# Products of the low part last, and four slots in place of five for the raw chunks of two graph layers

**Profile.** One profiled execution on the slowest core, in us unless ns is written; L12 is line 12 of the kernel. 1 busy time (PEld: TensorE's weight loads), 2 busy tenths in 40 slices (PEclk: granted clock), 3 DMA queues, 4 the chain that ended last, 5 costly groups with the idle time before them and its releaser, 6 DMA issues.

```text
span 1163.3 us, 14976 instructions
## 1 busy us (share of the span) xinstructions
PE 1158.0 (100%) x5375; PEld 964.5 (83%) x5375; DVE 993.6 (85%) x921; ACT 628.6 (54%) x846; POOL 60.0 (5%) x109
## 2 busy tenths in 40 slices
PE   9999999999999999999999999999999999999998
PEld 7888888888888888888888888888888888888887
DVE  8998877888778788888988889787999889889987
ACT  6656655565565543454454544545676666565331
POOL 1000000000000000000000000000000000000000
PEclk9999999999999999999999999999999999999999
DMA  7599888888898869898998998989999999998550
GB/s 271 173 361 329 323 308 316 310 301 314 312 338 297 313 206 326 314 318 306 308 335 304 321 330 309 331 302 364 394 373 377 358 379 356 353 391 309 216 183 36
DMA packets 101161, 359.64 MB, mean 309 GB/s; under 512 B 11168, under 2 KB 12000, under 8 KB 101088
## 3 DMA queue, kind: packets, MB, share of 16 engines
q1 hardware_dynamic: 88032, 312.78, 74.5%
q0 software_dynamic: 12768, 45.65, 11.0%
q10 hardware_dynamic: 288, 0.26, 0.1%
HBM read 303.04 MB, written 55.61 MB: 308 GB/s over the span
## 4 chain that ended last, share of the span: by engine, by line
PE 98%; DVE 1%; ACT 0%; DMA 0%; issue 0%; DVEq 0%; ACTq 0%
PE main L1353 31%; PE main L1355 31%; PE main L1354 31%; PE made L1355 1%; PE made L1353 1%; PE made L1354 1%; PE made L1466 1%; PE turned L1402 0%; PE made L1380 0%; DMA x_all<-x_rows 0%; DVE stats L910 0%; ACT x_all L676 0%; PE made L1387 0%; DVE g_lo L906 0%; DVE h_head L906 0%
## 5 line engine op out<-in xcount | busy, mean ns | idle before, releaser
L1355 PE MATMUL main<-lo,g_hi 128*128 128x512 f32 x1280 | 498.3, 389 | 0.0
L1353 PE MATMUL main<-hi,g_hi 128*128 128x512 f32 x1196 | 468.0, 391 | 0.0
L1354 PE MATMUL main<-hi,g_lo 128*128 128x512 f32 x1196 | 465.5, 389 | 0.0
L787 ACT ACTIVATE hi<-raw 128x1024 fp32r<-128x1024 f32 x256 | 271.0, 1060 | 279.0 <-PE main L1355 218.1
L906 DVE TENSOR_TENSOR lo<-raw,hi 128x1024 fp32r<-128x1024 f32 x256 | 312.8, 1222 | 121.2 <-PE main L1355 118.0
L1355 PEld LDWEIGHTS main<-lo,g_hi 128*128 128x128 f32 x1280 | 240.2, 188 | 50.1
L1353 PEld LDWEIGHTS main<-hi,g_hi 128*128 128x128 f32 x1196 | 224.5, 188 | 47.4 <-ACT hi L787 0.4
L1354 PEld LDWEIGHTS main<-hi,g_lo 128*128 128x128 f32 x1196 | 224.6, 188 | 45.4
L985 DVE SCALAR_TENSOR_TENSOR acc<-raw,acc 128x1024 f32<-128x1024 f32 x120 | 146.1, 1217 | 0.9
L1353 PE MATMUL main<-hi_last,g_hi 128*128 128x512 f32 x336 | 130.9, 390 | 0.0
L1354 PE MATMUL main<-hi_last,g_lo 128*128 128x512 f32 x336 | 130.7, 389 | 0.0
(11 more groups left out here) (174 smaller groups left out, 1097.9 us busy)
## 6 DMA issues: line engine op xcount, KB each, us to landing
raw<-adj_t SPq DMA_DIRECT2D x280, 512.0 KB, 5.9
rows_late<-adj_rows SPq DMA_DIRECT2D x64, 512.0 KB, 8.2
inc_mem<-made SPq DMA_DIRECT2D x46, 512.0 KB, 6.6
nat<-adj_rows SPq DMA_DIRECT2D x32, 512.0 KB, 5.8
xblk<-adj_rows SPq DMA_DIRECT2D x32, 512.0 KB, 5.6
h_old<-h_mem POOLq DMA_DIRECT2D x28, 512.0 KB, 6.9
raw_first<-inc_mem SPq DMA_DIRECT2D x22, 512.0 KB, 6.6
raw_first<-adj_t SPq DMA_DIRECT2D x22, 512.0 KB, 6.3
```

The lines of the kernel that those rows point to most:

```text
L787: nc.scalar.activation(hi_at(n), raw_at(n), ACT.Copy).then_inc(hi_ready, 1)
L1353: nc.tensor.matmul(dest, stationary[HI], moving[HI], start=start, stop=False)
L1354: nc.tensor.matmul(dest, stationary[LO], moving[HI], start=False, stop=False)
L1355: return nc.tensor.matmul(dest, stationary[HI], moving[LO], start=False, stop=stop)
```

**Timings so far.**

- median of three runs: 1165.06 us (1164.74 to 1165.12)
- the profiled execution's own time: 1165.1 us
- its span in the profile: 1163.3 us
- TensorE products (PE): 1158.0 us busy
- TensorE weight loads (PEld): 964.5 us busy
- VectorE (DVE): 993.6 us busy
- ScalarE (ACT): 628.6 us busy
- DMA: 359.64 MB, mean 309 GB/s

**Reference program.**

```python
h = relu(layernorm(x))
for W in (W1, W2):                       # two graph layers
    h = relu(concat([h, adj @ h], axis=1) @ W)
x = x + h
h = relu(layernorm(x))                   # the hypergraph layer
mask = (adj > 0).astype(float32)
head = mask / max(sqrt(sum(mask * mask, axis=-1)), 1e-12)
inc = adj + head
x = x + (inc @ h) / sum(inc, axis=-1)
```

**Patch.** The twelve products of a chunk are put in another order: for both halves of the features and both k-tiles first the eight products that read the high part, then the four that read the low part. The wait for the low part moves from ahead of the twelve to ahead of the last four. The ring of raw chunks in the graph layers goes from five slots to four; the tensor keeps its five, as the third layer still uses slots 1 to 4. The third layer's pair 2, in slots 3 and 4, waits for the low part of the last graph chunk instead of the one before it.

```diff
-RING, HI_RING, LO_RING = 5, 3, 2
+RING, HI_RING, LO_RING = 4, 3, 2
...
-        raw = sb("raw", [P, RING, CW])
+        raw = sb("raw", [P, RING + 1, CW])
...
-                load_chunk(2 * i - 2)
-                if 2 * i - 1 < RING:
-                    load_chunk(2 * i - 1)
+                for n in range(2 * i - 2, min(2 * i, RING)):
+                    load_chunk(n)
...
                 elif i == 2:
-                    sp.wait_ge(lo_ready, 2 * CHUNKS - 1)
+                    sp.wait_ge(lo_ready, 2 * CHUNKS)
...
-            def chunk_products(q, c, parts, begins, ends):
-
+            def chunk_products(q, c, parts, begins, ends, low):
...
+                def g_of(m, f, s):
+                    return m[layer_of(q) % 2][:, c * CT + s, f * P:(f + 1) * P]
+
+                columns = [[part[:, s * BW:(s + 1) * BW] for s in range(CT)] for part in parts]
                 for f in range(K):
                     for s in range(CT):
-                        g = [m[layer_of(q) % 2][:, c * CT + s, f * P:(f + 1) * P] for m in (g_hi, g_lo)]
-                        ins = three(main[:, q % 2, f, :], g, [part[:, s * BW:(s + 1) * BW] for part in parts],
-                                    begins and s == 0, ends[f] and s == CT - 1)
+                        nc.tensor.matmul(main[:, q % 2, f, :], g_of(g_hi, f, s), columns[HI][s],
+                                         start=begins and s == 0, stop=False)
+                        nc.tensor.matmul(main[:, q % 2, f, :], g_of(g_lo, f, s), columns[HI][s],
+                                         start=False, stop=False)
+                pe.wait_ge(lo_ready, low)
+                for f in range(K):
+                    for s in range(CT):
+                        ins = nc.tensor.matmul(main[:, q % 2, f, :], g_of(g_hi, f, s), columns[LO][s],
+                                               start=False, stop=ends[f] and s == CT - 1)
                 ins.then_inc(chunk_done, 1)

             def products(n):
                 q, c = n // NC, n % NC
                 pe.wait_ge(hi_ready, n + 1)
-                pe.wait_ge(lo_ready, n + 1)
-                chunk_products(q, c, (hi_at(n), lo_at(n)), c == 0 and q >= DIRECT, [c == NC - 1] * K)
+                chunk_products(q, c, (hi_at(n), lo_at(n)), c == 0 and q >= DIRECT, [c == NC - 1] * K, n + 1)
...
                 for s, c in enumerate(chunks_of(i)):
-                    pe.wait_ge(hi_ready, first(i) + (s + 1 if i == 0 else 2))
-                    pe.wait_ge(lo_ready, first(i) + (s + 1 if i == 0 else 2))
+                    ready = first(i) + (s + 1 if i == 0 else 2)
+                    pe.wait_ge(hi_ready, ready)
...
-                    chunk_products(2 * NB + b, c, parts, j + s == 0, ends)
+                    chunk_products(2 * NB + b, c, parts, j + s == 0, ends, ready)
```

**Forecast.** The prediction took TensorE to bound both graph layers, the new order to save at most 0.7 us and four slots to cost 7 us in the second layer: 1172 us, 8 times in 10 between 1164 and 1187.

**After the run.** The edit cost 2.7% of the run time.

The changed kernel takes 1196.28 us (median of four, 1194.27 to 1199.14) against 1164.91 us before: a ratio of 1.0271, interval 1.0259 to 1.0283, so 31 us slower. The prediction had 1172 us, with 1187 as the upper end of its range.

A forecast was written before the change was run, and what follows sets the result against it.

The forecast's parts named there:

- the new order is worth at most 0.7 us: Both graph layers: running the low part's products last removes at most the 0.7 us that TensorE's weight loads idle in waits.
- a loop of loads over four chunks: Second layer: two loads, high part, next chunk's low part, then sum; 12.2 us for four chunks with the landing shown.
- The size of that loss, 7 us: Second layer: a third of 22 us, as landings reach 10 us and little slack is left for late ones.
- the case that every load landed like the one shown: Second layer: ScalarE can start 7.8 us after the second load leaves; 0.7 us lost 31 times, 22 us.
- the median landing of all loads, 6.4 us: Second layer: with this landing the loop takes 10.8 us for four chunks and nothing is lost.
- TensorE's own pace: Second layer, taken from 430 to 797 us: 11.5 us for four of its 128 chunks, with the products with W.
- the difference of loop and pace, 0.7 us: Second layer: the loop's 12.2 us against TensorE's 11.5 us for four chunks, lost 31 times if loads land as shown.
- That the first layer would lose nothing: First graph layer: the sum follows its own chunk, so the fourth slot was expected to cost nothing.
- the forecast's way to no loss: Second layer: landings stay near the median or shorten, the loop stays under TensorE's 11.5 us; time 1165 us.
- The direction and its chance, 0.67 for slower: Whole kernel: slower 0.67, within 0.2% 0.25, faster 0.08.

**Why the prediction was wrong in its size.**

The main cause of the outcome is the ring of four slots in place of five, and it costs in two places. With five slots and the new order of products the kernel took 1164.2 us, as before; with four slots and the old order 1196.3, as the whole change. Of the 31 us about 11 are lost in the first block (the first 16 chunks), where a load waits for a count that VectorE does late, and about 20 in the second layer, where a slot comes free too late for the loads to keep TensorE's pace. With five slots in the second layer alone 10.8 us of loss stayed, with five in the first block alone 20.0.

- **That TensorE bounds both layers and hardly waits for a low part, so that the new order is worth at most 0.7 us:** right. The order alone gave a ratio of 0.9992 (0.9983 to 1.0002).
- **That the slot of a made chunk closes a loop of loads over four chunks:** right. In the second layer VectorE turns every other chunk into a chunk of `inc` in two operations. The second, the sum, runs behind the next chunk's low part, and only then can the slot be loaded again. With the sum moved directly behind the first operation, four slots kept, TensorE's waits for high parts fell from 19.4 us to 0.3 and the layer's loss from 21.8 to 4.0 us. So it is not the smaller number of loads in flight by itself that costs most of it.
- **The size of that loss, 7 us:** wrong by a factor of three; it was 21.8. The forecast worked out 22 us for the case that every load landed like the one shown, then took a third, since the median landing of all loads, 6.4 us, made the loop shorter than TensorE's four chunks. That step failed: the median mixes both loads of each pair, and only the second stands in the loop, issued 1.0 us after the first with the store of a made chunk between. Second loads landed in 7.58 us in the mean in the changed kernel, and in 7.58 in the kernel before too, firsts in 5.64 and 5.87. The loop's mean terms sum to 12.55 us, and the layer ran at 12.48 for four chunks. TensorE's own pace was set too short as well, 11.5 us for four chunks instead of 11.81: the forecast divided 367 us by all 128 chunks of the layer, but in the kernel before the low parts of its first and last chunk start 376.9 us apart. That the difference of loop and pace, 0.7 us, came out right is luck, as both were about 0.3 us too short.
- **That the first layer would lose nothing:** wrong, and 11 us of the outcome. The argument (the count that frees a slot follows its own chunk directly) holds for the blocks after the first: from chunk 16 to chunk 127 no more time was lost. In the first block VectorE puts the statistics and reciprocals of the layernorm between low parts and counts. With four slots the load of chunk 5 waited for a count that ended at 36.8 us instead of one that was done at 29.7 us. ScalarE sat idle for 6.95 us, and the layernorm's root, behind that high part in ScalarE's order, held up VectorE and then TensorE (5.25 us idle, then products at the lower clock of 1.2 GHz). The forecast looked at no row of the first 60 us but those of weight loads, which show no wait before the change and say nothing on how far off one is. With five slots in the first block alone chunk 16 came only 0.3 us later than in the kernel before.
- **That landings might shorten as the loads spread, and save the time (the forecast's way to no loss):** they did not where it counts. In the second layer the DMA share fell from 0.90 to 0.85 and the median landing from 6.4 to 6.2 us, but the second loads, which stand in the loop, took 7.58 us in both kernels. The Trainium skill, DMA: Bandwidth & Descriptors, Latency and other measured facts, has a smaller fixed cost of a transfer under a lighter load of the memory; the median moved that way, by 0.2 us.
- **The direction and its chance, 0.67 for slower:** right, by the loop in the second layer; a third of the loss came from the first block, where none was forecast.

What stays open: why the second layer's loss varied when only the first block had five slots (the kernel took 1176 to 1191 us in four runs; the three slower ones had a mean granted clock of 0.997 instead of 1.000, which explains a part), and what makes good the last 1.6 us on the way into the third layer. No run tried either.

**What to carry to other kernels.**

A ring of slots closes a loop: load, every reader of the slot in the order of its engine, load again. Add up the terms of the transfer that stands in that loop, not the median of all transfers, and compare the sum with what the bounding engine needs for as many chunks as there are slots; where it is longer, the difference is lost every turn, and moving the slot's last reader earlier can be worth nearly as much as another slot.

Do this for each phase with an order of its own, the start above all: an in-order engine that waits for one late load holds up whatever stands behind it, so that the price of a late chunk is paid by other work. That the bounding engine shows no waits tells nothing of how close the next wait is.

**What the runs showed of the hardware.**

In the changed kernel a gap of 5.25 us on TensorE went with a granted clock of 0.50 and was followed by products 0.43 us apart instead of 0.227; a gap of 2.0 us was followed by a clock of 0.66 over 4 us. So a late load can cost more than its own wait: TensorE's two gaps in the first block come to 7.3 us, and the lag they left is 11.2. The work at the lower clock between, 4.5 and 3.4 us of it, accounts for some 3.7 us of the difference, an estimate from the two spacings.

Two 512 KB loads issued 1.0 us apart, with a store of the same size between, didn't land alike: the second took 7.58 us in the mean and the first 5.64.
